# Feed-forward weight halves formed in rows and turned by transposing transfers in SBUF instead of by TensorE

### What is the reference?

```python
def fp4_quant_dequant(x):            # blocks of 16 along the last dim
    xb = x.reshape(shape[:-1] + (shape[-1] // BLOCK, BLOCK))
    scale = jnp.maximum(jnp.max(jnp.abs(xb), axis=-1, keepdims=True) / 6.0, jnp.float32(1e-12))
    xn = xb / scale
    idx = jnp.searchsorted(_MID, jnp.abs(xn))
    return (_GRID[idx] * jnp.sign(xn) * scale).reshape(shape)

def fp4_linear(x, w):
    return jnp.einsum('bsk,nk->bsn', fp4_quant_dequant(x), fp4_quant_dequant(w))

# x (4, 2048, 512); w_gate, w_up (1408, 512); w_down (512, 1408)
h = _layernorm(x) * (1 + ca) + sa
x = x + ga * _L0_attn_ref(h, ...)    # 16 heads; the 409 queries of largest norm per head attend to all keys
h = _layernorm(x) * (1 + cb) + sb
x = x + gb * fp4_linear(silu(fp4_linear(h, w_gate)) * fp4_linear(h, w_up), w_down)
```

### What does the change do?

The two f16 halves of a unit are now formed before it is turned, in rows, by ACT and DVE from `f_quant` in SBUF into two new tiles `f_rows`; SP then issues two transposing transfers SBUF to SBUF, `f_rows` to `f_hi` and `f_lo`. The 132 TensorE transposes and the bank `f_ps` are gone. ACT and DVE make one instruction for each unit instead of one for each bank. A unit is turned at the place in SP's list where it was stored, and stored half a block later.

```diff
         f_amax, f_scale, f_inv = (m.sb(f"f_{k}", [P, FF // BLK], F32) for k in ("amax", "scale", "inv"))
         f_mg = m.sb("f_magic", [P, FF], F32)
         f_quant = m.sb("f_quant", [P, FF], F32)
+        f_rows = [m.sb(f"f_row_{k}", [P, FF], F16) for k in ("hi", "lo")]
         f_hi, f_lo = ([m.sb(f"f_{k}", [P, FC, P], F16),
                        spare[:, FF + at:FF + at + FF // 2].bitcast(F16).rearrange("p (c n) -> p c n", n=P)]
                       for k, at in (("hi", 0), ("lo", FF // 2)))
...
         lists = m.sb("l_lists", [BH, SLOTS], F16)
 
         mm = [m.ps(f"mm{k}", [P, D]) for k in range(4)]
-        f_ps = m.ps("f_ps", [P, N])
         c_ps = m.ps("c_ps", [P, N])
         g_ps = [m.ps(f"g_ps{k}", [P, N]) for k in range(2)]
 
...
         def is_down(i):
             return i >= GATE_UNITS
 
-        def banks_before(i):
-            return 2 * min(i, GATE_UNITS) + len(T2_CHUNKS) * max(i - GATE_UNITS, 0)
-
         def loads_through(i):
 
             return sum(1 if is_down(k) else 2 for k in range(i % 2, i + 1, 2))
...
 
             return max((k for k in range(i) if buffer_of(k) == buffer_of(i)), default=None)
 
-        def banks_of(i):
-            return T2_CHUNKS if is_down(i) else [(k * KC, KC) for k in range(2)]
-
         def columns(i):
             return FF if is_down(i) else 2 * D
 
-        def bank_of(i, k):
-
-            return f_ps if i < ONE_BANK else (f_ps, g_ps[0], g_ps[1])[k]
-
         ahead.clear_sems()
 
         def unit_at(s, g):
...
         def last_unit(s, g):
 
             return UNIT_IN.get((s * GROUPS + g) // KC - 1)
+
+        def turned_unit(s, g):
+
+            return UNIT_IN.get((s * GROUPS + g) // KC - 2)
 
         with nc.Block() as block:
             @block.sync
...
                         sp.dma_start(t[:, 0:D], gate_rows[i]).then_inc(loaded, 16)
                         sp.dma_start(t[:, D:2 * D], up_rows[i]).then_inc(loaded, 16)
 
+                def turn_unit(i):
+                    u, n = buffer_of(i), columns(i)
+                    if unit_ahead(i) is not None:
+                        sp.wait_ge(f_stored[u], 16 * stores_through(unit_ahead(i)))
+                    hold(sp, flo_done, i + 1, con["held"]["sp"])
+                    for row, turned in zip(f_rows, (f_hi[u], f_lo[u])):
+                        sp.dma_start_transpose(turned[:, 0:n // P, :], row[:, 0:n]).then_inc(f_turned, 16)
+
                 def store_unit(i):
                     u = buffer_of(i)
-                    sp.wait_ge(flo_done, banks_before(i) + len(banks_of(i)))
+                    sp.wait_ge(f_turned, 32 * (i + 1))
                     for part, t in ((0, f_hi[u]), (1, f_lo[u])):
                         if is_down(i):
                             sp.dma_start(scratch["dn"][part].rearrange("p c (r n) -> r p c n", n=P)[i - GATE_UNITS],
...
                         load_unit(i)
 
                 def done_unit(s, g):
+                    if turned_unit(s, g) is not None:
+                        store_unit(turned_unit(s, g))
                     if last_unit(s, g) is not None:
-                        store_unit(last_unit(s, g))
+                        turn_unit(last_unit(s, g))
 
                 def store_keys(s):
                     b, j = divmod(ORDER[s], PER_B)
...
                         for n in range(4):
                             sp.dma_start(scratch["mod"][:, 2 + n, :], mods[32 * n:32 * n + B, :]).then_inc(mod_stored, 16)
                     done_unit(s, KC)
+                store_unit(UNITS - 1)
                 store_values(BLOCKS - 1)
                 sp.wait_ge(k_stored, 32 * BLOCKS)
                 sp.wait_ge(v_stored, 16 * BLOCKS)
...
                     elif step == 6:
                         ve.tensor_tensor(src, src, mg, ALU.add).then_inc(f_step, 1)
                     else:
-                        need(ve, f_turned, banks_before(i))
+                        need(ve, flo_done, i)
                         ve.tensor_tensor(f_quant[:, 0:n], src, mg, ALU.subtract).then_inc(f_read, 1)
 
-                def low_of_unit(i, k):
-                    if k < len(banks_of(i)):
-                        c0, n = banks_of(i)[k]
-                        ve.wait_ge(fhi_done, banks_before(i) + k + 1)
-                        ve.scalar_tensor_tensor(out=f_lo[buffer_of(i)][:, c0:c0 + n, :],
-                                                in0=bank_of(i, k)[:, 0:n * P].rearrange("p (c n) -> p c n", n=P),
-                                                scalar=F_UP, in1=f_hi[buffer_of(i)][:, c0:c0 + n, :], op0=ALU.mult,
-                                                op1=ALU.subtract).then_inc(flo_done, 1)
+                def low_of_unit(i):
+                    n = columns(i)
+                    ve.wait_ge(fhi_done, i + 1)
+                    ve.scalar_tensor_tensor(out=f_rows[1][:, 0:n], in0=f_quant[:, 0:n], scalar=F_UP, in1=f_rows[0][:, 0:n],
+                                            op0=ALU.mult, op1=ALU.subtract).then_inc(flo_done, 1)
 
                 def take_mod(n):
                     if n == 0:
...
                             count_trial(k)
                         for unit, step in STEPS_AT.get(at, ()):
                             quantise(unit, step)
-                        if g % KC >= 2 and last_unit(s, g) is not None:
-                            low_of_unit(last_unit(s, g), g % KC - 2)
+                        if g % KC == 2 and last_unit(s, g) is not None:
+                            low_of_unit(last_unit(s, g))
                         if 0 < at - MODS <= 4:
                             take_mod(at - MODS - 1)
                         if 0 <= at - RANK < GROUPS:
...
                             keep_trial(k)
                         if (at - WARM) % 2:
                             first_head((at - WARM) // 2)
-                        if g % KC == KC - 1 and last_unit(s, g) is not None:
-                            low_of_unit(last_unit(s, g), 2)
 
             @block.scalar
             def _(act):
-                def high_of_unit(i, k):
-                    if k < len(banks_of(i)):
-                        c0, n = banks_of(i)[k]
-                        act.wait_ge(f_turned, banks_before(i) + k + 1)
-                        if k == 0 and unit_ahead(i) is not None:
-                            act.wait_ge(f_stored[buffer_of(i)], 16 * stores_through(unit_ahead(i)))
-                        act.activation(f_hi[buffer_of(i)][:, c0:c0 + n, :], bank_of(i, k)[:, 0:n * P].rearrange("p (c n) -> p c n", n=P),
-                                       ACT.Copy, scale=F_UP).then_inc(fhi_done, 1)
+                def high_of_unit(i):
+                    n = columns(i)
+                    act.wait_ge(f_done, i + 1)
+                    need(act, f_turned, 32 * i)
+                    act.activation(f_rows[0][:, 0:n], f_quant[:, 0:n], ACT.Copy, scale=F_UP).then_inc(fhi_done, 1)
 
                 def take_sums(p):
                     act.wait_ge(summed, p + 1)
...
                             act.activation(k_hi[:, :, :], k32[:, :, :], ACT.Copy).then_inc(khi_done, 1)
                         if g > KC:
                             take_values(s, g - KC - 1)
-                        if g % KC and last_unit(s, g) is not None:
-                            high_of_unit(last_unit(s, g), g % KC - 1)
+                        if g % KC == 1 and last_unit(s, g) is not None:
+                            high_of_unit(last_unit(s, g))
                         if at in SUM_AT:
                             take_sums(SUM_AT[at])
                         if (at - WARM) % 2 == 0:
...
                     pe.wait_ge(k_done, s * KC + t + 1)
                     three(mm[t][:, :], lambda k: h_hi[u][:, k, t * P:(t + 1) * P], lambda k: h_lo[u][:, k, t * P:(t + 1) * P],
                           lambda k: wv_hi[:, k, :], lambda k: wv_lo[:, k, :]).then_inc(v_ready, 1)
-
-                def turn_unit(i, k):
-                    if k < len(banks_of(i)):
-                        c0, n = banks_of(i)[k]
-                        if k == 0:
-                            pe.wait_ge(f_done, i + 1)
-                            if i == ONE_BANK:
-                                pe.wait_ge(taken, PARTS)
-                        if i < ONE_BANK:
-                            need(pe, flo_done, banks_before(i) + k)
-                        elif i == ONE_BANK:
-                            pe.wait_ge(flo_done, banks_before(i))
-                        else:
-                            pe.wait_ge(flo_done, banks_before(i - 1) + min(k + 1, len(banks_of(i - 1))))
-                        for c in range(n):
-                            last = pe.transpose(bank_of(i, k)[:, c * P:(c + 1) * P], f_quant[:, (c0 + c) * P:(c0 + c + 1) * P],
-                                                con["ident"][:, :])
-                        last.then_inc(f_turned, 1)
 
                 def modulations():
                     for k in range(2):
...
                             keys(s, g)
```

(2 more changed lines are left out.)

### Where does the old version spend its time?

The page is one execution under the profiler, slowest core; times in us unless marked ns, Lnnn a source line. Parts: engine busy times, 40 slices in busy tenths (PEclk is TensorE's granted clock), DMA queues, the critical chain, the costliest instruction groups (busy, mean ns, idle before and its releaser), DMA issues.

```text
span 3264.3 us, 49910 instructions
## 1 busy us (share of the span) xinstructions
PE 3159.4 (97%) x16684; PEld 1473.9 (45%) x16684; DVE 2544.5 (78%) x3769; ACT 1143.1 (35%) x1607; POOL 1562.5 (48%) x1420
## 2 busy tenths in 40 slices
PE   7998999899999999999999999999999999999998
PEld 3543454333333333333455555555555555555554
DVE  4657876566666666666789998998899999888995
ACT  6862323356666666665311111111111111111111
POOL 3432224266666666664544444444444444444442
PEclk9999999999999999999999999999999999999999
DMA  6856748655233343324110000110101000000000
GB/s 236 281 175 212 208 119 217 190 151 165 80 111 103 83 121 93 82 80 125 45 30 32 29 29 29 32 32 29 32 29 29 29 32 32 29 29 32 29 20 17
DMA packets 203480, 282.17 MB, mean 86 GB/s; under 512 B 59897, under 2 KB 115577, under 8 KB 202633
## 3 DMA queue, kind: packets, MB, share of 16 engines
q1 hardware_dynamic: 187016, 274.41, 27.8%
q0 software_dynamic: 16384, 6.76, 1.0%
HBM read 169.36 MB, written 111.70 MB: 86 GB/s over the span
## 4 chain that ended last, share of the span: by engine, by line
PE 74%; ACT 2%; DVE 2%; issue 1%; POOL 1%; DMA 0%; SPq 0%; ACTq 0%; POOLq 0%; DVEq 0%
PE bank L1648 12%; PE pair L2181 9%; PE pair L2183 9%; PE pair L2182 9%; PE pair L1637 7%; PE pair L1599 5%; PE bank L2203 4%; PE bank L2205 4%; PE bank L2204 4%; ACT shared L1540 2%; PE pair L2160 2%; PE pair L2162 2%; PE pair L2161 2%; PE bank L2193 1%; PE pair L2193 1%
## 5 line engine op out<-in xcount | busy, mean ns | idle before, releaser
L1435 DVE TENSOR_REDUCE top<-pair 128x1 f32<-128x1024 f32 x378 | 451.0, 1221 | 219.0 <-PE pair L1599 219.0
L1540 ACT ACTIVATE shared<-pair,p_bias 128x820 f32<-128x820 f32 x512 | 483.6, 945 | 369.7 <-PE pair L1637 369.6
L2181 PE MATMUL pair<-gu,xT_hi 128*128 128x512 f16 (+1 forms) x1536 | 555.0, 361 | 4.1 <-DVE bridge L1942 2.2
L2183 PE MATMUL pair<-gu,xT_lo 128*128 128x512 f16 (+1 forms) x1536 | 555.0, 361 | 0.0
L2182 PE MATMUL pair<-gu,xT_hi 128*128 128x512 f16 (+1 forms) x1536 | 555.0, 361 | 0.0
L1648 PE MATMUL bank<-shared,bridge 128*33 128x410 f32 x2048 | 404.8, 516 | 0.0
L1637 PE MATMUL pair<-q_exp,bridge 98*128 98x410 f16 x1024 | 267.6, 343 | 25.9 <-ACT shared L1540 25.4
L455 POOL DMA_INDIRECT q_sel<-q_d,chosen x256 | 245.8, 960 | 94.9 <-issue 79.0
L1396 POOL DMA_INDIRECT o_d<-o_rows,chosen x256 | 250.3, 978 | 81.5 <-issue 64.1
L2203 PE MATMUL bank<-dn,bridge 128*128 128x512 f16 x704 | 267.9, 381 | 0.0
L2204 PE MATMUL bank<-dn,bridge 128*128 128x512 f16 x704 | 267.8, 380 | 0.0
(11 more groups left out here) (280 smaller groups left out, 6036.9 us busy)
## 6 DMA issues: line engine op xcount, KB each, us to landing
bridge<-k_d SPq DMA_DIRECT2D x384, 128.0 KB, 3.3
v_d<-v SPq DMA_DIRECT2D x16, 1056.0 KB, 10.2
bridge<-v_d SPq DMA_DIRECT2D x64, 264.0 KB, 2.8
x<-in_x SPq DMA_DIRECT2D x16, 1024.0 KB, 8.6
q_d<-q SPq DMA_DIRECT2D x16, 1024.0 KB, 4.3
a_in<-o_d SPq DMA_DIRECT2D x64, 256.0 KB, 2.6
f_x<-in_x SPq DMA_DIRECT2D x64, 256.0 KB, 2.6
out<-shared SPq DMA_DIRECT2D x64, 256.0 KB, 2.0
```

The lines of the kernel that those rows point to most:

```text
L1435: ve.tensor_reduce(top[:, t, half:half + 1], ps[:, :, :].rearrange("p a n -> p (a n)"), AX.X, ALU.max, negate=True).then_inc(max_done, 1)
L1540: act.activation(p32[k % PB][:, :, :], ps_exp[:, :, 0:NQ], ACT.Exp, bias=con["p_bias"][:, 0:1], scale=scale).then_inc(p_done, 1)
L2181: pe.matmul(o, xT_hi[:, c, :], w_hi[:, c, c0:c0 + n], start=c == 0, stop=False)
L2183: last = pe.matmul(o, xT_lo[:, c, :], w_hi[:, c, c0:c0 + n], start=False, stop=c == KC - 1)
```

### How fast was the old version?

| | |
|---|---|
| time of the kernel before, median of 3 | 3267.48 us |
| the profiled execution | 3266.15 us, span 3264.3 us |
| PE busy over the span | 3159.4 us (97%) |
| DVE busy over the span | 2544.5 us (78%) |
| TensorE transposes of the weights (L1134) | 132, from 256.5 to 636.7 us |
| DMA moved | 282.17 MB, 86 GB/s over the span |

### What was predicted before the run?

TensorE was taken to bound the stage of keys and values. From 3267.5 us, 22 us came off for transposes and the bank wait and 5 us came back, giving 3250 us, range 3238 to 3292.

### What happened to the run time?

Run time stayed within half a per cent, down by 0.26%.

The changed kernel takes 3258.66 us (median of 10 runs, 3256.89 to 3260.8) against 3266.81 us for the kernel before (10 runs): a ratio of 0.9974, interval 0.9964 to 0.9984. It is 8.2 us faster, 0.26%, with an interval clear of 1, where 17 us were forecast. Run again beside the kernel before on another occasion the ratio was 0.9973 (0.9961 to 0.9984). The profiled execution took 3256.89 us, with a span of 3255.0 us.

The account below looks back on a forecast made before the run.

Parts of the forecast that it names:

- TensorE's own list sets the pace of the stage: Stage of keys and values: TensorE is busy 56 to 58 us of each 60 us at full clock.
- the transposes and the wait for the single bank are worth 22 us there: Keys and values: 132 transposes at 0.11 us give 14.5 us, TensorE's wait for low halves freeing the bank 7.4; 22 at most.
- 5 us of this come back, as DVE is the next limit: Around 300 to 360 us DVE is busy 56.3 of 60 us, so a faster TensorE only waits longer; 5 us lost.
- the transfers fit into the slack: Beside DMA 0.81 busy from 540 to 600 us, a unit's two halves cost 2 to 3 us at 228 GB/s, delaying nothing.
- ACT and DVE do the same as before: Forming the halves: ACT and DVE do the same columns as before, so neither gains nor loses much.
- The way to the other side: 480 to 640 us: transfers of 5 us or more saturate the queue, TensorE waits some 5 us in most blocks; slower 0.26.

### Why was the prediction right in direction and twice too large?

The kernel became 8.2 us faster (3266.8 to 3258.7 us); the prediction was 17 us faster, at 3250 us (the kernel before taken at 3267.5 us). The main cause of the outcome: taking 132 transposes off TensorE does free its time, 20 us in the end (with the halves formed in rows and nothing turned the kernel took 3247.3 us against 3267.5), and the 30 transposing transfers that replace them cost 11 us of it again (3247.3 against 3258.7 us). Below, a half block is 4 groups of 12 matmuls, of which the stage of keys and values has 32, and the boundary is TensorE's idle time between that stage and attention.

**That TensorE's own list sets the pace of the stage, and that the transposes and the wait for the single bank are worth 22 us there.** Right in mechanism, close in size. Without the transfers the stage from first to last matmul took 378.7 us against 396.8 before, 18.1 us less. A unit's two groups of four transposes cost the half block 0.87 us (11.23 to 10.36 us in one with nothing else), which is the 0.11 us each that was read from the timeline. The wait for the bank was worth more than its own length: where it was longest, 3.6 us in the second half block, TensorE's granted clock had fallen to 1.2 GHz at its end for some 3.4 us, and that half block went from 16.5 to 10.4 us. What the sum did not have is a gain outside the stage: the boundary was 12.0 us before and 9.4 us without the transfers, as the store of the last values no longer stood behind a store of weights that was not ready.

**That 5 us of this come back, as DVE is the next limit.** The mechanism was right, the size in part luck: 22 forecast less 18.1 measured leave 3.9 us, but TensorE's wait for the counts of the norm search took only 2.2 us of it (6.9 to 9.1 us without the transfers, 9.0 us with them). Another 1.6 us lie in the first half block, which carries no unit and was longer in that trace because TensorE stayed longer at the lower clock level with which it begins.

**That the transfers fit into the slack, because nothing on TensorE's path waits for them directly.** This is the step that failed. It looked only for who reads the turned halves, and not for who stands behind the transfers in SP's list and beside them on the DMA engines. Three things came of it:

- The end of the stage. SP's list there is: transfers of the last unit, wait for their landing, store of the unit, store of the last values; and attention starts only when all of them have landed, the values last. The value store was issued at 627.7 us, 5.1 us after ACT had made the values. The boundary was 12.0 us before, 15.2 us with the change, and 9.4 us without transfers. With the value store put ahead of the last unit's store it was 12.3 us and the kernel took 3253.3 us. So about half of the price (5.8 us) was paid at this one place, and half of that (2.9 us in the trace; the medians differ by 5 us) by the order alone.
- The time of the transfers themselves. They were priced at 2 to 3 us for a unit's two halves, by the 228 GB/s of ordinary transfers. One of 256 KB took 3.2 us to land, and the 30 held SP's queue for 1.9 us each on average, up to 6.1 us where the DMA engines were full (one of 352 KB, at a DMA share of 1.44). Plain copies of the same 256 KB landed in 2.4 to 2.5 us, and the 30 held SP for 0.8 us each; with them the kernel took 3253.7 us. The row tiles are a single pair, so one unit's halves wait for the transfers of the unit before: ACT waited 4.95 us for that, until 528.3 us, and the 25th half block grew by 1.1 us. With copies that wait was 2.6 us and the half block did not grow.
- A collision in the 27th half block, 12.3 us before, 16.1 with the change, 11.9 without transfers. So the three places are 5.8, 1.1 and 4.2 us of the price. The DVE timeline of the changed kernel shows how the collision begins (start, length, idle time before):

```profile
548.77 3.88 DVE L843 SCALAR_TENSOR_TENSOR f_row_lo<-f_quant,f_row_hi 128x1024 f16<-128x1024 f32 x1 [2.62 <-ACT f_row_hi L1045]
552.59 1.61 DVE L835 TENSOR_TENSOR t_spare<-t_spare,f_magic 128x1408 f32<-128x1408 f32 x1
554.23 1.62 DVE L838 TENSOR_TENSOR f_quant<-t_spare,f_magic 128x1408 f32<-128x1408 f32 x1
555.77 0.68 DVE L962 TENSOR_REDUCE top<-c_ps 128x1 f32<-128x512 f32 x1
```

and TensorE's where it ends:

```profile
556.51 0.39 PE L1188 MATMUL c_ps<-bridge,q_max 96*128 96x512 f16 x1 [3.44 <-DVE top L962]
```

ACT's wait for the transfers of the unit before, and the two instructions of POOL that matter after it:

```profile
528.33 1.06 ACT L1045 ACTIVATE f_row_hi<-f_quant 128x1024 f16<-128x1024 f32 x1 [4.95 <-DMA f_lo<-f_row_lo]
...
538.97 1.94 POOL L787 TENSOR_TENSOR f_quant<-f_quant,f_scale 128x1024 f32<-128x1024 f32 x1 [10.17 <-DVE f_quant L838]
...
547.49 4.08 POOL L801 TENSOR_TENSOR k_lo<-k,k_hi 128x2048 f16<-128x2048 f32 x1
```

and the same two of POOL in the kernel without transfers:

```profile
536.59 1.93 POOL L776 TENSOR_TENSOR f_quant<-f_quant,f_scale 128x1024 f32<-128x1024 f32 x1 [6.20 <-DVE f_quant L827]
...
544.39 4.09 POOL L790 TENSOR_TENSOR k_lo<-k,k_hi 128x2048 f16<-128x2048 f32 x1
```

ACT makes the high half late, as it first waits 4.9 us for a value store to land (3.8 us without transfers); DVE waits 2.6 us for the high half, and its low half then takes 3.9 us instead of 1.2 because POOL's low half of the keys runs beside it from 547.49 to 551.57 us. The maximum of the next score comes late and TensorE stands still for 3.4 us. Its granted clock then falls to 1.2 GHz, for 3.4 us from about 557.7 us, 1.2 us after it has begun to work again; that dip is in no other half block of the middle of the stage and not in the trace without transfers. There POOL's low half of the keys had started at 544.4 us and held up another DVE instruction, and TensorE waited 0.9 us. With plain copies the collision remains (15.3 us, low half 3.8 us), so it hangs on there being transfers, not on their turning.

By the traces, what makes POOL late is ACT's wait for the single pair of row tiles. With the high half made only at 528.3 us DVE falls behind, and hands the next unit to POOL at 538.97 us in place of 536.59 (the half blocks begin within 1.4 us of each other in the two traces, the changed kernel's the earlier): 2.4 of the 3.1 us by which POOL comes late to the keys. The other 0.7 us lie in its gathers between the two. With plain copies ACT waited 2.6 us, and POOL came to the two at 538.16 and 546.68 us. A mere load on the DMA engines is not enough for it: with the transposing transfers beside TensorE's own transposes these engines were busy 1.00 and 0.95 of the time from 480 to 540 and 540 to 600 us, and POOL took the same 7.8 us from the one instruction to the other as in the kernel before. This is read from the waits of the traces; no run took away the wait for the row tiles alone, as a second pair of them would.

**That ACT and DVE do the same as before.** Right in amount, wrong in kind for DVE. The low half now has both operands in SBUF, where it read one from PSUM before. The low halves before took 0.55 to 0.69 us for each bank in every case, also in the three that ran wholly beside POOL's low half of the keys; after, 1.2 us for a unit of gate and up and 1.6 us for one of down, but 5.0, 3.9 and 3.1 us in three cases in which POOL's low half of the keys had started first. That alone is not the price: such cases are also in the trace without transfers (4.9, 4.1 and 3.1 us), the fastest of all. The Trainium skill, "SBUF — State Buffer", section "SBUF: two separate sides", says of the port pair that DVE and GpSimd share that it is "an exclusive lock, not a bandwidth split": a DVE operation with two SBUF inputs and a GpSimd operation that reads SBUF do not run on it together, and the one that starts second is blocked. This trace agrees: POOL's 4.08 us ended at 551.57 us and the low half, 1.22 us alone, 1.1 us later, 3.88 us after its start.

**The way to the other side, transfers several times slower that make TensorE wait in most blocks (3295 us, just outside the stated range of 3238 to 3292).** It did not come: the waits that the transfers made longer were in two half blocks and at the boundary. But the same transfers beside TensorE's own transposes made the kernel slower, 3272.6 against 3267.5 us; what made the change a gain was only that it freed more than it cost.

The Trainium skill, "Advanced Engine Details and Errata", section "X-Bar Transpose (TRN2)", says that transposing transfers are as fast as regular ones on this chip. Here they are not, for 256 KB within SBUF: 3.2 us to landing against 2.4 and 2.5 us, and 57.5 us of the issuing queue for all 30 of them against 24.0 us. By that rule the change would have taken the 3253.7 us that it took with copies.

### What carries over to other kernels?

When work moves from an engine to transfers, the result is seldom wanted soon; look instead at what stands behind the transfers in the issuing queue, above all a wait for their landing ahead of the transfer that ends a stage. Here the swap of two lines was worth about 5 us by the medians (4.0 us by the start of attention in the traces), beside the 8 us of the whole change. Look as well at who waits before the tile that a transfer reads may be written again: by the traces, one such wait of 4.95 us came back 20 us later as a collision on other engines. Price a transposing transfer by what it holds of its issuing queue as well as by its bytes, and test its price by putting a plain copy in its place. A DVE instruction that used to read PSUM and now reads SBUF alone may be as long as before by itself (1.2 us for a unit against two of 0.6 to 0.7 us here), and three to four times as long beside POOL (3.9 and 5.0 us).

### What did the runs show of the hardware?

- A transposing transfer of 256 KB within SBUF held the SP queue for 1.3 us at best and 3.4 us at most, one of 352 KB up to 6.1 us where the DMA engines were full (1.9 us on average over 30), against 0.8 us on average for a copy; the 30 went in packets of about 250 bytes, 34,750 for 8.64 MB, the copies in 4,318.
- The stores of the units held SP for 66.3 us against 41.5 us in the kernel before, for the same bytes. That is not the turning: it was 66.2 us with plain copies and 49.4 us without any transfer, and only 37.5 us where the transposing transfers stood right ahead of these stores in the kernel before. What decides it was not found.
- 3.4 us of idle time of TensorE in the middle of a busy stage went with a fall of its granted clock to 1.2 GHz for 3.4 us; so did the wait of 3.6 us for the single bank in the kernel before, and a wait of 3.0 us in the run with copies (matmuls of 0.61 us in place of 0.38). A wait of 2.1 us, which stands near 411 to 421 us in every trace, did not.
- A DVE instruction with both inputs in SBUF that began while POOL made its low half of the keys ended 1.1 us after POOL had (548.77 to 552.65 us, POOL to 551.57), where it takes 1.2 us alone; with one input in PSUM it took its usual 0.69 us beside the same POOL instruction.
